# A sequence kernel's opening: taps, the fourth root, the second gate and the fourth convolution reordered

**Trace summary.** The page is one execution under the profiler, slowest core; times in us unless marked ns, Lnnn a source line. Parts: engine busy times, 40 slices in busy tenths (PEclk is TensorE's granted clock), DMA queues, the critical chain, the costliest instruction groups (busy, mean ns, idle before and its releaser), DMA issues. The chain is left out here.

```text
span 2744.1 us, 50515 instructions
## 1 busy us (share of the span) xinstructions
PE 2577.5 (94%) x16744; PEld 2377.2 (87%) x16744; DVE 2376.0 (87%) x3388; ACT 2216.7 (81%) x4949; POOL 2138.6 (78%) x2244
## 2 busy tenths in 40 slices
PE   7999999999999999999999999999999986899992
PEld 6899999999999999999999999999999875677762
DVE  5899999999999999999999999999999997122124
ACT  5899999999999999999999999999999962111113
POOL 4798888988889888898888988889888883434314
PEclk9999999999999999999999999999999997999996
DMA  2122222222222222222222222222222222224227
GB/s 96 57 79 79 78 79 78 79 79 77 80 78 78 79 76 80 78 79 78 76 81 79 78 78 76 81 78 79 78 76 78 74 76 91 67 75 107 61 48 256
DMA packets 145456, 224.97 MB, mean 82 GB/s; under 512 B 37804, under 2 KB 84652, under 8 KB 144044
## 3 DMA queue, kind: packets, MB, share of 16 engines
q1 hardware_dynamic: 124084, 188.96, 22.4%
q0 software_dynamic: 9216, 12.59, 2.6%
q10 hardware_dynamic: 11896, 20.19, 2.1%
HBM read 188.61 MB, written 33.05 MB: 81 GB/s over the span
## 5 line engine op out<-in xcount | busy, mean ns | idle before, releaser
L806 DVE TENSOR_TENSOR_SCAN H<-DA,PM 128x704 f32<-128x704 f32 (+1 forms) x824 | 1297.7, 1595 | 0.0
L1052 POOL TENSOR_TENSOR H<-H,CB 128x640 f32<-128x640 f32 (+1 forms) x824 | 1205.7, 1477 | 114.2 <-DVE H L806 112.6
L519 ACT ACTIVATE DA<-DT,SM 128x160 f32<-128x160 f32 (+1 forms) x3200 | 1069.0, 422 | 1.2
L1091 PE MATMUL YB<-H,ID 128*128 128x160 f32 (+1 forms) x6592 | 1032.9, 308 | 0.2 <-POOL H L1052 0.2
L1091 PEld LDWEIGHTS YB<-H,ID 128*128 128x128 f32 x6592 | 971.6, 191 | 16.4 <-issue 11.2
L774 DVE TENSOR_TENSOR PM<-PM,BB 128x640 f32<-128x640 f32 (+1 forms) x824 | 667.7, 810 | 0.2
L528 ACT ACTIVATE DA<-DA 128x2560 f32<-128x2560 f32 x204 | 473.0, 2319 | 1.7
L968 POOL TENSOR_TENSOR FC<-SN,HALF 128x4 f32<-128x4 f32 x206 | 232.7, 1129 | 42.0 <-DVE SN L813 38.1
L1104 PE MATMUL PAZ<-XN,RB 128*128 128x160 f32 x1648 | 251.3, 306 | 10.0 <-POOL XN L935 8.0
L1114 PEld LDWEIGHTS PAZ<-XB,CD 128*128 128x128 f32 x1664 | 237.5, 188 | 16.8
L1620 POOL DMA_INDIRECT YA<-YS,IG x48 | 75.2, 1566 | 219.7 <-ACT YS L1451 208.1
(11 more groups left out here) (191 smaller groups left out, 2821.3 us busy)
## 6 DMA issues: line engine op xcount, KB each, us to landing
BB<-Bd SPq DMA_DIRECT2D x208, 320.0 KB, 3.4
CB<-Cd SPq DMA_DIRECT2D x206, 320.0 KB, 3.3
W<-in_w ACTq DMA_DIRECT2D x16, 1024.0 KB
XT<-in_xT SPq DMA_DIRECT2D x52, 160.0 KB, 2.2
XR<-in_xp SPq DMA_DIRECT2D x208, 40.0 KB
X2d<-VV SPq DMA_DIRECT2D x208, 40.0 KB
YA<-VV SPq DMA_DIRECT2D x208, 40.0 KB
HI<-YA SPq DMA_DIRECT2D x6, 1024.0 KB, 10.0
```

The costliest lines, as they stand in the source:

```text
L519: eng.activation(DA[:, c0:c0 + k1, :, a, m, 1:11].rearrange("p c b t -> p b c t"), DT[:, j % 2, a].rearrange("p b (c t) -> p b c t", c=2)[ ...
L806: eng.tensor_tensor_scan(H[:, q % 3, u, 0:n], decays(c, g)[:, u], DBX(u)[:, 0:n], 0.0, ALU.mult, ALU.add).then_inc(s_scan, 1)
L1052: eng.tensor_tensor(h, h, cb, ALU.mult).then_inc(s_hc, 1)
L1091: mm = eng.matmul(yv, ID[:], hv[:, :, :, n, 0:w], start=False, stop=n == 15)
```

**Old kernel.**

| what | before |
|---|---|
| median of 3 runs | 2746.71 us (2746.57 to 2748.25) |
| profiled execution | 2746.24 us, its span 2744.1 us |
| DVE busy over the span | 2376.0 us, 87% |
| PE busy | 2577.5 us, 94% |
| ACT busy | 2216.7 us, 81% |
| POOL busy | 2138.6 us, 78% |
| scan, L806 | 824 of them, mean 1595 ns |
| DVE busy at 0 to 20, 20 to 40, 40 to 60 us | 5.28, 7.04, 18.68 us |
| DVE busy at 60 to 80, 80 to 100, 100 to 120 us | 19.12, 14.72, 17.41 us |
| DVE busy at 120 to 140, 140 to 160 us | 20.00, 20.00 us |

**Computes.**

```python
def attn(x, ...):                       # x [8, 1024, 256], DI = 512, 16 states
    xn = x * rsqrt(mean(x * x, -1) + 1e-6) * norm_w
    x_branch, gate = split(xn @ W_in.T)
    xc = silu(causal_conv4(x_branch) + conv_b)
    dt = soft_clamp(softplus(xc @ W_dt.T + b_dt), 0.001, 0.1, 0.5)
    Bp, Cp = xc @ W_B.T, xc @ W_C.T
    dA = exp(soft_clamp(dt[..., None] * A, -8.0, 8.0, 0.5))
    for t in range(1024):
        h = h * dA[t] + dt[t] * Bp[t] * xc[t]
        if t % 10 == 0:
            h = h * min(20 / norm(h), 1)
        y[t] = sum(h * Cp[t]) + D_param * xc[t]
    return x + scale * (y * silu(gate)) @ W_out.T

x = layernorm(x + attn(x))
x = layernorm(x + moe_top2_of_8(x))     # router, 8 experts of 256 x 1024, ReLU
```

**Change tried.** All 16 diagonal tap matrices of the convolution are built on VectorE; GpSimd built eight of them. The fourth root is taken from PSUM beside the second and third ones into a buffer of its own (`RST3`, a part of the still unused second slot of SG), without the copy through RST; the fourth normalization is done on GpSimd near the end of turn 0, and the second gate, which writes that slot, waits for it. The first gate's tanh stands ahead of block 1's step tanh. The third convolution's product with its tanh (`conv_gate(2)`) stands one scan earlier on VectorE. On ScalarE the last of the second block's decay tanhs and the second gate's tanh stand ahead of block 2's step log and tanh. The squares of block 4 go from ScalarE to GpSimd, which waits for the second gate, and the first seven decay tanhs of block 2 stand behind `branch_out(3)`.

```diff
...
         s_zero, s_xch, s_bc0, s_lim0, s_log0 = sem("zero"), sem("xch"), sem("bc0"), sem("lim0"), sem("log0")
-        s_arg, s_argp, s_da0, s_as, s_tap = sem("arg"), sem("argp"), sem("da0"), sem("as"), sem("tap")
+        s_arg, s_argp, s_da0, s_as = sem("arg"), sem("argp"), sem("da0"), sem("as")
         early = Part(Router(RB, IOE), 0, EARLY)
...
 
-        PRE_C, PRE_W, PRE_CV, N_PRE = 9, 13, 21, 25
+        PRE_C, PRE_W, PRE_CV, N_PRE = 9, 13, 29, 33
         LOGS = "natural_log_exp_and_others"
...
 
+        RST3 = SG[:, 1, 0, :, 0:20]
+
         def live0(t):
...
         users_pa = [
-            (3, s_ms, lambda j: j - 2),
+            (3, s_ms, lambda j: j - 3),
             (2, s_xb, lambda j: j + 1),
...
             root_log(2, PA[:, 320:480])
+            eng.wait_ge(s_ssum, 4)
+            eng.activation(RST3, YB[1][:, 320:480].rearrange("p (b t) -> p b t", t=20), ACT.Ln,
+                           bias=CST[:, 0:1]).then_inc(s_root, 1)
+            root_exp(2)
+            gate_tanh(0)
             step_tanh(1)
-            root_exp(2)
-            eng.wait_ge(s_ssum, 4)
-            gate_tanh(0)
+            eng.wait_ge(s_root, 4)
+            eng.activation(RST3, RST3, ACT.Exp, scale=-0.5).then_inc(s_rs, 1)
             first_decays(3)
-            mean_out(3, YB[1][:, 320:480])
             state_squares(2)
...
             state_squares(3)
-            step_log(2)
-            eng.wait_ge(s_ms, 1)
-            root_log(3, RST[:])
-            step_tanh(2)
-            root_exp(3)
+            second_tanh(3)
             eng.wait_ge(s_xc, 3)
             gate_tanh(1)
-            second_tanh(3)
+            step_log(2)
+            step_tanh(2)
             eng.wait_ge(s_z64, 128)
...
                         state_squares(q - 1)
-                    if s == 0 and ok(i + 3):
+                    if s == 0 and i > 1 and ok(i + 3):
                         eng.wait_ge(s_sg, i + 1)
...
                         if ok(i + 3):
-                            eng.wait_ge(s_ms, i + 1)
+                            eng.wait_ge(s_ms, i)
                             root_log(i + 3, RST[:])
...
                     if ok(i + 1):
-                        decay_tanh(i + 1, DUE[s], DUE[s + 1])
+                        decay_tanh(i + 1, DUE[s] if i > 1 or s != 1 else 0, DUE[s + 1] if i > 1 or s else 0)
                     if s == 15 and ok(i + 1):
...
             for k in range(4):
-                for a in (2, 3):
+                for a in range(4):
                     eng.tensor_scalar(CD[:, k, a], ID[:], CW[:, a, k:k + 1], None, ALU.mult).then_inc(s_pre, 1)
...
                         mult(q, u)
-                    if s == (6 if i else 13) and ok(i + 2):
+                    if s == 6 and i and ok(i + 2):
                         conv_gate(i + 2, BOTH)
...
 
+                    if i == 0 and s == 12:
+                        conv_gate(2, BOTH)
                     if s == 2 and live and i > 0:
...
                     if i == 1 and s == 1:
+                        eng.wait_ge(s_xn, 4)
                         gate(1)
...
                 eng.wait_ge(s_xt[j % 2], one(j))
-                eng.wait_ge(s_xc, 2)
+                if j == 4:
+                    eng.wait_ge(s_sg, 2)
+                else:
+                    eng.wait_ge(s_xc, 2)
                 eng.tensor_tensor(TB[:, 2 * half:2 * half + 2].rearrange("p a b t -> p a (b t)"), XT[:, j % 2], XT[:, j % 2],
...
             eng.memset(DA[:, 0:4, :, :, :, 0:1].rearrange("p c b a n t -> p (c b a n) t"), 0.0).then_inc(s_zero, 1)
-            eng.wait_ge(s_small, 32)
-            eng.wait_ge(s_pre, PRE_C + 1)
-            for k in range(4):
-                for a in (0, 1):
-                    eng.tensor_scalar(CD[:, k, a], ID[:], CW[:, a, k:k + 1], 0.0, ALU.mult, ALU.add).then_inc(s_tap, 1)
             x_normed(0)
...
                         limit(1)
+                    if i == 1 and s == 0:
+                        x_squares(4, 0)
+                    if i == 1 and s == 2:
+                        time_step(2)
                     if i == 0 and s == 11:
...
                                               ALU.mult).then_inc(s_argp, 1)
+                    if i == 0 and s == 15:
+                        eng.wait_ge(s_rs, 4)
+                        eng.wait_ge(s_gt, 4)
+                        eng.tensor_tensor(XN[:, 1].rearrange("p k (b t) -> p k b t", t=20),
+                                          XT[:, 1].rearrange("p k (b t) -> p k b t", t=20),
+                                          RST3.unsqueeze(1).to_broadcast([128, 2, 8, 20]), ALU.mult).then_inc(s_xn, 1)
                     if s == (8 if i else 15) and ok(i + 2) and ok(i + 3):
...
                         skip_x(i + 1)
-                if i == 0:
-                    time_step(2)
-                    x_normed(3)
 
...
             conv(0, 1, PZ).then_inc(s_cv, 1)
-            eng.wait_ge(s_tap, 8)
             conv(0, 0, PA).then_inc(s_cv, 1)
...
             project(2, 256, PZ).then_inc(s_br, 1)
-            eng.wait_ge(s_ms, 1)
+            eng.wait_ge(s_root, 4)
             norm(2)
...
             conv(2, 1, PZ).then_inc(s_cv, 1)

```

**Forecast.** VectorE, with no idle time in the loop, was taken as the bound, so only the opening's waits could be won: 3.7 + 0.5 + 0.6, about 4.8 us off 2746.7, gave 2741.9 us, range 2737.8 to 2744.8.

**Outcome.** The edit hardly moved the run time (-0.22%).

Over 16 runs each the changed kernel took 2741.35 us (2740.58 to 2744.81) and the kernel before 2747.68 us (2746.38 to 2748.78); the ratio is 0.9978, with an interval of 0.9971 to 0.9986. The profiled execution of the changed kernel took 2744.81 us, the longest of its 16, so its trace shows less than the usual gain. The experiments say where the rest lies.

What follows compares the result with a forecast made beforehand.

Steps and rivals of the forecast that it cites:

- That VectorE's end of the opening is carried on: Loop: VectorE has no idle time, 50.00 us busy in 50, so only the opening's waits can be won.
- The taps, 3.7 us and some 0.5 us more from TensorE: Opening, block 0: 16 taps on VectorE start the first projection near 10.8 us, 3.7 sooner; perhaps 0.5 us more.
- The 0.5 us from TensorE: Opening, around the first projection: perhaps some 0.5 us more, from TensorE being less idle ahead of it.
- That the third product ahead of a scan eats VectorE's slack: Third block's XC: wait grows from 0.79 to about 2.4 us, eating nearly all of 2.10; second gate moves 0.2 us.
- The fourth chain, 0.6 us credited: Block 4's squares to fourth convolution: squares on GpSimd start 1.4 us sooner; 0.6 us credited of VectorE's 5.54 idle.
- The step that failed: Fourth chain: seven decay tanhs on ScalarE between branch's copy and convolution's tanh cut the 1.4 us start to 0.6 credited.
- The sum, 4.8 us: Whole kernel: 3.7 + 0.5 + 0.6, about 4.8 us off 2746.7, giving 2741.9 us, close to the edge of 0.2%.
- The case given the larger chance, a change within 0.2%: Whole kernel: time within 0.2% of before, chance 0.51, against 0.44 for faster and 0.05 for slower by over 0.2%.
- The strongest way to slower: States' factors: GpSimd delivers them late, VectorE waits in several groups, 2750 us; slower by over 0.2% had chance 0.05.

**Why the total was right, and its two largest terms were not.**

**The main cause.** All 16 taps on VectorE let GpSimd normalize block 0 and TensorE start its first projection sooner, and block 4's squares on GpSimd right behind the second gate start the fourth block's chain sooner. With all taps on VectorE as the only change the kernel took 2744.80 us against 2747.41, 2.6 us less; with eight taps back on GpSimd and everything else changed it took 2745.08 us, 2.3 us less; both together took 2741.66 us, 5.75 less. The interval of each half reaches a ratio of 1, so the split between the two is rough. VectorE is full in the recurrence, 2000.00 us busy from 200 to 2200 us in both kernels, so the time at which it gets the fourth block's XC (what the convolution gives behind its gate) is carried through it. The kernel before got it at 102.37 us; the changed kernel with nine multiplications more ahead of block 1's time step, whose output nothing uses and which left its median where it was (2741.31 us), got it at 97.25 us: 5.1 of the measured 6.3 us. Of these, 2.2 us are there at the third block's XC (69.17 to 66.92 us) and 2.9 us come between it and the fourth. The last 1.2 us appear in no pair of traces; the traced execution of the kernel before was 1.4 us under its median (2746.24 against 2747.68 us), which is about as much.

**That VectorE's end of the opening is carried on: right, up to the experts.** In eight traces of seven kernels the fourth XC came between 94.79 and 102.37 us, and the first transfer of the routing that the chain of waits shows behind the recurrence started 2184.3 to 2185.1 us after it in each. Behind that the executions differ again: the first expert's 64 matmuls took 21.49 us before and 23.15 in the profiled execution of the changed kernel.

**The taps, 3.7 us and some 0.5 us more from TensorE: the mechanism was right, the size was not, 2.6 us alone (3.4 us by putting eight back).** The first projection was to start near 10.8 us and started at 11.73. VectorE's scaling of the projection weights was taken at the 1.41 us it had before, but where it ran beside GpSimd's taps before, it now runs beside GpSimd's normalization and takes 2.01 us; GpSimd's took 1.42 us, where it took 0.85 before. The Trainium skill, "SBUF — State Buffer", section "Who interferes with whom", has VectorE's tensor_scalar in its two-port mode and GpSimd lock each other out for whole instructions. The trace roughly agrees: half of 1.41 us and then 0.85 us from 9.57 on gives 11.13 us, and GpSimd ended at 11.03; of VectorE's two scalings the first took 0.75 us and the second, beside GpSimd, 1.35. With eight taps back on GpSimd, which then run beside it, the scaling took 1.41 us again, 0.75 us each. No run here took one of the two engines' work away.

The 0.5 us from TensorE is not shown. I argued that it would be less idle ahead of the projection and so run faster, and had no row for it. The 16 multiplications of that projection took 3.89, 4.32, 4.53, 4.60, 4.61 and 4.61 us in the six traces with all taps on VectorE, and 3.91 and 4.63 us in the two with eight on GpSimd: they differ by 0.7 us from one execution to the next on either side. The first XC came at 19.68 to 21.41 us in the six and at 22.82 and 23.92 us in the two, 2.7 us sooner on average, in line with the medians.

**That the third product ahead of a scan eats VectorE's slack: right, and worth more than I gave it.** The idle before it grew from 0.79 to 2.42 us, 2.4 predicted, and VectorE reached the second gate with no wait left. From the third XC to the gate it took 14.8 us before and 14.1 after, so the gate moved by 0.7 us and not 0.2. I gave this only as lost slack. With the product put back behind the scan the kernel took 2738.56 us, 3.1 us less than with it ahead: 1.5 us of VectorE, and the rest behind it, where in the trace TensorE ran the fourth block's 16 projection multiplications in 2.34 instead of 4.01 us. This piece of the change is a loss. Why the loss is more than 1.5 us is open: TensorE idled 1.91 us there instead of 3.40, but with eight taps back on GpSimd it idled 3.41 us and took 2.34 us as well.

**The fourth chain, 0.6 us credited: too small by a factor of four to five, 2.3 us by the medians and 2.8 in the trace.** The step that failed was to subtract ScalarE's seven decay tanhs from a start that was 1.4 us sooner. The start was 1.7 us sooner (85.08 against 86.81), near enough. But from the branch's copy XB to the fourth XC it took 9.85 us before (92.52 to 102.37) and 9.85 us after (89.75 to 99.60): the tanhs filled the 2.11 us that ScalarE had been idle there and cost nothing in this execution. Where the projection was fast they did cost something: with the third product put back, and with eight taps back on GpSimd, the second half of the convolution was done 0.7 us before ScalarE was free for its tanh, and the same stretch took 10.3 us. The other 1.0 us came from TensorE: the mean squares took 0.78 instead of 1.41 us, and the projection 4.01 instead of 4.47. In the kernel before the granted clock had fallen to 0.50 by 86 us, ahead of the mean squares at 86.81; in the changed one it fell at the same time, when they were done. With block 4's squares back on ScalarE the mean squares took 1.41 us and the projection 4.47 again, and the kernel took 2743.44 us, 2.1 us more than the 2741.31 us with the nine unused multiplications in the same set of runs. A part of this may be chance: with the taps as the only change, and this chain as it was before, the projection took 3.29 us.

**The sum, 4.8 us, against 6.3 us measured.** It lies in the range of 2737.8 to 2744.8 us, but by luck in part, since two errors partly cancel: the taps were too large by 1.6 us (0.8 by putting eight back), the chain too small by 1.7 (by the medians) or 2.2 (in the trace). That the forecast time, 2741.9 us, is only 0.55 us from the measured 2741.35 is luck too: it was counted from 2746.7 us, the median of 3 runs of the kernel before, and its median over 16 runs was 2747.68. The gain itself was forecast 1.5 us too small. The case given the larger chance, a change within 0.2%, is not what came: the ratio of 0.9978 is just beyond it, though its interval (0.9971 to 0.9986) reaches to within it.

**The strongest way to slower.** The factors of the states did come late on GpSimd, once: VectorE waited 0.94 us for the first carry of turn 1 behind the gate (91.43 us). It didn't repeat in the opening, and VectorE waits 3.16 us for the fourth XC behind it, so it costs nothing.

**What stays open.** Both profiled executions of the changed kernel fell into its rare kind, above 2744.5 us, in which block 1's time step ran at the lowered clock, the taps' lead was gone by 57 us, and the first expert's 64 matmuls took 23.15 us. Why the profiled ones are of that kind isn't known, and no usual execution of the changed kernel itself was traced. The chain's parts (squares on GpSimd, the early fourth root, the gate's tanh ahead) weren't all tried one by one: only the squares and the place of the third product were.

**What to carry to other kernels.**

Where one engine is full in the loop, price an opening by the moment at which that engine gets its last awaited operand, and follow each lead to that moment: a lead of 2.8 us at the first projection was worth about 2.6 us at the end, and in some executions nothing was left of it by 57 us. When an engine's work is moved into another's idle time, as the decay tanhs were, nothing is to be subtracted before that idle time is used up; where the work beside them was faster, the same tanhs cost about 0.5 us. And look at the durations behind a wait of TensorE too, in more than one trace: the same 16 multiplications took 2.34 to 4.47 us, as much as the waits that the change shortened. Last, try each piece alone: one piece of this change cost 3.1 us, half of what the whole brought.

**What the runs showed of the hardware.**

- **The same code runs at either clock.** Ahead of block 1's time step TensorE is idle about 3 us in every kernel but the one that fills this time. In 38 to 46 us the granted clock was 0.57 in the changed kernel, 0.79 before, and 1.00 with taps alone and with the third product back, the last having the changed kernel's program up to that point. The 32 multiplications took 6.99, 6.19, 4.51 and 4.51 us, and 6.19 us with block 4's squares back on ScalarE, which also has the changed kernel's program up to there. By the trace the two levels are 1.00 and 0.50, 2.4 and 1.2 GHz. The Trainium skill, "TensorE: Matmul & The Clock Gate", section "What's actually happening", has the gate know these two levels only and calls the cold count of one kernel run-variable; the traces agree with both (0.50 in every whole microsecond from 39 to 45 us of the changed kernel, 1.00 before 38 and from 46 us; 6.99, 6.19 and 4.51 us for one program).
- **The length of a pause did not decide how fast the work behind it ran.** Ahead of the fourth block's mean squares TensorE idled 5.13, 5.12, 4.67, 3.40, 3.41 and 1.91 us (before, taps alone, squares on ScalarE, changed, eight taps back on GpSimd, third product back), and the 16 projection multiplications behind them took 4.47, 3.29, 4.47, 4.01, 2.34 and 2.34 us. Where they took 2.34 us the granted clock stayed at 1.00. In the changed kernel it fell to 0.50 only at 86 us, after TensorE had started again at 85.08; before, it fell in the pause, at about 85.8 us.
- **The clock row says little of the first microseconds.** From 12 to 16 us the profile of the changed kernel has 1.00 in it, but the 16 multiplications there took 4.61 us, and the same number at 1.00 took 2.34 us from 77.47 us on.
- **A switch of ScalarE's tables** cost the load and no more: in the changed kernel the gate's tanh ends at 81.56 us, the load takes 1.28 us from 81.58, and the log starts at 82.87 us.
